# Attention and expert kernel on one core: rewoven order of the first two attention units, stacking transfers by four heads, added TensorE products, value products in two steps

### What is the reference?

```python
y  = modulated_linear(x, cond)                      # (2, 512, 128), clipped at +-256
# attention over 8 heads of depth 16; the sequence is cut in four tiles of 128,
# tile e uses the first 128 >> e channels of norm(y) for q, k, v and of the result for o
attn = softmax(q @ k.T * 128**-0.5) @ v
x1 = x + y + attn @ o_w[:m, :m].T + o_b[:m]
# mixing attention: in every row 16 heads of depth 8 attend to each other
kx = modulated_linear(x1, cond).reshape(B, N, 16, 8)
A  = softmax(einsum("bnhd,bnjd->bnhj", kx, kx) / sqrt(8))
x2 = modulated_linear(einsum("bnhj,bnjd->bnhd", A, kx), cond)
# 8 experts of width 512, the two best by gate, gelu between
out = x1 + sum_e gelu(x2 @ W1[e] + b1[e]) @ W2[e] * combine[e] + b2 terms
```

### Which lines change?

TensorE's program gets small products of a matrix of ones with itself, whose results nobody reads (`keep_busy`), at many places of the fill. Each stacking transfer is cut in two, for heads 0 to 3 and for heads 4 to 7, with a semaphore of its own for each batch and group; the channels of queries and keys are laid out so that a group's are neighbours. Maximum scores, probability scores and value products of units 0 and 1 are ordered tile by tile. Unit 1 uses PSUM bank 7 where it used bank 4. On VectorE the second batch's low parts are made one by one behind the row maxima, among the work of the first attention's end and of the mixing attention, and three of four `w1_low` stand behind `denominators(1)`. For unit 0 the value products are made in two steps of eight heads, and `mix_back` waits for each. In `start_output` the copy of x1 is a transpose pass.

```diff
+        def bank_of(u):
+            return OUTB[0] if u == 1 else SMALL
...
-            def stack(b, g):
+            def stack(b, g, i):
...
-                first = parts[:, b, 0, q_part, :]
+                first = parts[i * GROUP * DH0:(i + 1) * GROUP * DH0, b, 0, q_part, :]
...
-                stack(b, 0)
+                stack(b, 0, 0)
+                stack(b, 0, 1)
                 sp.wait_ge(s["qmid_ok"], b + 1)
-                stack(b, 2)
+                stack(b, 2, 0)
...
                 sp.wait_ge(s["kparts_ok"], b + 1)
-                stack(b, 4)
+                stack(b, 4, 0)
+                for g in range(1, PARTS):
+                    stack(b, g, 1)
...
+            def keep_busy(n, bank):
+                for _ in range(n):
+                    mm(PB[:, bank, 0:P], ones[:, :], ones[:, :], start=True, stop=True)
...
+                    if u == 0 and r % (H1 // VALUE_STEPS) == 0:
+                        pe.wait_ge(s["value_ok"], value_steps(0, t) - VALUE_STEPS + r // (H1 // VALUE_STEPS) + 1)
...
+                if u == 0 and e % EC == 0:
+                    pe.wait_ge(s["w1_ok"], e // EC + 1)
...
+            for c in range(E // EC):
+                pe.wait_ge(s["w1_high"], c + 1)
+                keep_busy(3, SMALL)
...
-            pe.wait_ge(s["st_ld0"], 16 * PARTS)
-            for h in range(GROUP + 1):
+            pe.wait_ge(s["st_ld00"], 16 * PARTS)
+            for h in range(GROUP):
                 max_scores(0, h)
+                keep_busy(1, PROBB + 1)
+            pe.wait_ge(s["st_ld01"], 16 * PARTS)
+            max_scores(0, GROUP)
+            keep_busy(1, PROBB + 1)
             max_rows(0)
-            for h in range(GROUP + 1, H0):
-                max_scores(0, h)
+            max_scores(0, 5)
+            keep_busy(1, PROBB + 1)
...
             pe.wait_ge(s["nm_ld0"], 16 * TU)
-            prob_scores(0, range(0, 4))
...
+            for n in range(5):
+                one_score(12 + n)
...
+                prob_scores(0, (n,))
+            for n in range(3):
+                one_score(17 + n)
+                prob_scores(0, (5 + n,))
+            for n in range(2):
+                one_score(20 + n)
+                values(0, 0, (n,))
...
+            values(0, 1, (2, 3))
+            keep_busy(2, PROBB + 1)
             denominators(0)
+            max_rows(2)
+            keep_busy(2, PROBB + 1)
             reciprocals(0)
-            max_rows(2)
+            keep_busy(3, PROBB + 1)
             attn_out(0)
+            keep_busy(2, PROBB + 1)
             keys(0)
...
-            prob_scores(1, range(0, 2 * H0))
-            pe.wait_ge(s["K2_ok"], 1)
+            for h in range(H0):
+                prob_scores(1, (2 * h, 2 * h + 1))
+                keep_busy(1, OUTB[0])
             values(1, 0)
...
# VectorE
-            low_parts(1, 0, 5)
-            low_parts(1, 1, 7)
             value_tiles(0, 2)
-            value_tiles(1, 6)
             w1_low(0)
...
             minus_max(2)
-            w1_low(1)
-            w1_low(2)
+            low_part(1, 0, 5)
             denominators(0)
-            w1_low(3)
-            dve.wait_ge(s["st_ld0"], 16 * PARTS)
+            middle_part(1, 0)
+            last_part(1, 0)
...
             normalise(0)
+            low_part(1, 1, 7)
             first_residual(0)
+            middle_part(1, 1)
             take_keys(0)
-            key_sums(0)
+            key_sums(0, 1)
             mix_scores(0)
+            value_tiles(1, 6)
...
             denominators(1)
+            w1_low(1)
+            w1_low(2)
+            w1_low(3)
```

More of the change, by code:

```diff
@@ L46 @@
 EC = 2
+VALUE_STEPS = 2
 def columns(*fields):
@@ L79, in build @@
         MAXB, PROBB, SMALL, HIDB, INITB, OUTB = 0, 2, 4, 5, 2, (7, 1, 7, 1, 7, 1, 7, 2)
+        SPAREB = 6
         ones = sb("ones", [P, P])
@@ L216, in key_products, with value_products @@
                                         window(tile, [[DH1, NR], [1, D]]), ALU.mult)
[L218 to L223, removed]
+        def value_products(engine, tile, first=0, count=H1):
+            w = swei[:, tile, :, first:first + count]
+            weights = bass.AP(tensor=w.tensor, offset=w.offset, ap=[list(w.ap[0]), [1, count], [H1, H1], [0, DH1]])
+            return engine.tensor_tensor(wide[:, tile, first:first + count, :].rearrange("p r (h d) -> p r h d", h=H1), weights,
+                                        window(tile, [[DH1, count], [DH1, H1], [1, DH1]], first), ALU.mult)
         def adds_on_pool(u):
@@ L232, in stages, with value_steps @@
             return c if c < U else None, v if v < U else None
+        def bank_of(u):
+            return OUTB[0] if u == 1 else SMALL
         def summed(u):
             return H1 if u == 0 else H1 // 4
+        def value_steps(u, t):
+            return VALUE_STEPS * (t + 1) if u == 0 else VALUE_STEPS * TU + (u - 1) * TU + t + 1
         def mix_bank(u):
@@ L276, in stack_all @@
                 sp.wait_ge(s["khi_ok"], b + 1)
-                stack(b, 0)
+                stack(b, 0, 0)
+                stack(b, 0, 1)
                 sp.wait_ge(s["qmid_ok"], b + 1)
-                stack(b, 2)
+                stack(b, 2, 0)
                 sp.wait_ge(s["qparts_ok"], b + 1)
-                stack(b, 5)
+                stack(b, 5, 0)
                 sp.wait_ge(s["kmid_ok"], b + 1)
-                stack(b, 1)
-                stack(b, 3)
+                stack(b, 1, 0)
+                stack(b, 3, 0)
                 sp.wait_ge(s["kparts_ok"], b + 1)
-                stack(b, 4)
+                stack(b, 4, 0)
+                for g in range(1, PARTS):
+                    stack(b, g, 1)
             def minus_max(n):
@@ L416, in _, with max_scores @@
             project(1, "v", 6)
-            def max_scores(u, h):
-                for i in range(TU):
+            def keep_busy(n, bank):
+                for _ in range(n):
+                    mm(PB[:, bank, 0:P], ones[:, :], ones[:, :], start=True, stop=True)
+            def max_scores(u, h, tiles=range(TU)):
+                for i in tiles:
                     n = (u * H0 + h) * TU + i
@@ L444, in prob_scores, with values @@
                     last.then_inc(s["sT_ps"], 1)
-            def values(u, g):
+            def values(u, g, key_tiles=range(NT)):
                 b = u // HALVES
                 pe.wait_ge(s["exp_ok"], (u * H0 + (g + 1) * GROUP) * 2)
-                for kt in range(NT):
+                for kt in key_tiles:
                     for hh in range(GROUP):
-                        last = mm(PB[PAD * hh:PAD * (hh + 1), SMALL, 0:UT], vaug[:, b * NT + kt, g * GROUP + hh, :],
+                        last = mm(PB[PAD * hh:PAD * (hh + 1), bank_of(u), 0:UT], vaug[:, b * NT + kt, g * GROUP + hh, :],
                                   pT[:, g, hh, kt, :], start=(kt == 0), stop=(kt == NT - 1), skip_group_check=True,
                                   tile_position=(0, PAD * hh))
-                last.then_inc(s["pv_ps"], 1)
+                if kt == NT - 1:
+                    last.then_inc(s["pv_ps"], 1)
             def denominators(u):
@@ L462, in denominators @@
                         at = (t * NG + g) * GROUP
-                        last = mm(PB[:, SMALL, at:at + GROUP], oraw[:, g, t * P:(t + 1) * P], late_in[:, LATE["den_pick"]], start=True, stop=True)
+                        last = mm(PB[:, bank_of(u), at:at + GROUP], oraw[:, g, t * P:(t + 1) * P], late_in[:, LATE["den_pick"]], start=True, stop=True)
                 last.then_inc(s["den_ps"], 1)
@@ L471, in reciprocals @@
                         at = g * UT + t * P
-                        last = tr(PB[:, SMALL, at:at + P], rbc[:, t, g, :], ident)
+                        last = tr(PB[:, bank_of(u), at:at + P], rbc[:, t, g, :], ident)
                 last.then_inc(s["rb_ps"], 1)
@@ L479, in attn_out @@
                     e = (u % HALVES) * TU + i
-                    rows = min(P, PAD * (D >> e) // DH0)
                     here = slice(i * P, (i + 1) * P)
-                    last = mm(PB[:, SMALL, here], late_in[0:rows, LATE["o"]][:, e * D:(e + 1) * D], onorm[0:rows, 0, here],
+                    last = mm(PB[:, bank_of(u), here], late_in[:, LATE["o"]][:, e * D:(e + 1) * D], onorm[:, 0, here],
                               start=True, stop=(e > 0))
                     if e == 0:
-                        last = mm(PB[:, SMALL, here], late_in[:, LATE["o_hi"]], onorm[:, 1, here], start=False, stop=True)
+                        last = mm(PB[:, bank_of(u), here], late_in[:, LATE["o_hi"]], onorm[:, 1, here], start=False, stop=True)
                 last.then_inc(s["ao_ps"], 1)
@@ L492, in keys @@
                 for t in range(TU):
-                    last = mm(PB[:, SMALL, t * P:(t + 1) * P], x1T[:, ucols(u, t)], wk1[:, u // HALVES, :], start=True, stop=True)
+                    last = mm(PB[:, bank_of(u), t * P:(t + 1) * P], x1T[:, ucols(u, t)], wk1[:, u // HALVES, :], start=True, stop=True)
```

(104 more changed lines are left out.)

26 lines of the change are left out of this document (15 added, 11 removed).

### Where does the old version spend its time?

How to read it: one execution, slowest core, us unless ns; L and a number is a source line. 1 busy time by engine, 2 the same in 40 slices (tenths; PEclk the granted TensorE clock), 3 DMA queues, 4 the chain that set the end, 5 groups by cost and what they waited for, 6 DMA issues and landing times.

```text
span 261.1 us, 4209 instructions
## 1 busy us (share of the span) xinstructions
PE 221.6 (85%) x1633; PEld 168.0 (64%) x1633; DVE 166.5 (64%) x341; ACT 142.0 (54%) x299; POOL 27.1 (10%) x25
## 2 busy tenths in 40 slices
PE   3978088994688888997899999889999989999995
PEld 2465012442513565685589968765998899989995
DVE  2569889667488339796962786969248787350112
ACT  4249601660185146358787564886776865665530
POOL 8310000000050000300001240000016100000000
PEclk9999655597555899999999999999999999999999
DMA  5902950000001900000000000000000000000000
GB/s 162 412 0 63 259 242 1 3 0 3 3 0 51 193 0 0 0 4 0 4 0 3 0 20 4 2 0 3 0 3 1 23 0 0 4 20 3 0 3 20
DMA packets 5297, 9.82 MB, mean 38 GB/s; under 512 B 598, under 2 KB 4254, under 8 KB 5022
## 3 DMA queue, kind: packets, MB, share of 16 engines
q1 hardware_dynamic: 5278, 9.56, 12.4%
HBM read 5.84 MB, written 0.52 MB: 24 GB/s over the span
## 4 chain that ended last, share of the span: by engine, by line
PE 51%; DVE 10%; ACT 10%; issue 2%; POOL 1%; DVEq 0%; ACTq 0%
PE PB L559 18%; PE PB L539 6%; PE PB L452 5%; PE PB L541 4%; PE PB L540 4%; DVE nmax L971 4%; ACT hT L819 3%; ACT pT L751 3%; PE PB L442 3%; PE PB L501 2%; PE PB L424 2%; POOL early L215 1%; PE PB L528 1%; PE PB L463 1%; ACT L751 1%
## 5 line engine op out<-in xcount | busy, mean ns | idle before, releaser
L819 ACT ACTIVATE hT<-PB,early_in 128x256 f32<-128x256 f32 x128 | 51.0, 474 | 30.2 <-PE PB L541 29.8
L559 PE MATMUL PB<-w,hT 128*128 128x128 f32 x512 | 63.0, 276 | 0.0
L559 PEld LDWEIGHTS PB<-w,hT 128*128 128x128 f32 x512 | 60.2, 192 | 0.4
L971 DVE TENSOR_REDUCE nmax<-PB 128x1 f32<-128x512 f32 x64 | 40.6, 685 | 12.0 <-PE PB L424 11.3
L751 ACT ACTIVATE pT<-PB 128x512 f32<-128x512 f32 x64 | 35.1, 595 | 16.5 <-PE PB L442 16.2
L539 PE MATMUL PB<-x2h,w1h 128*128 128x256 f32 x128 | 40.7, 318 | 2.4 <-ACT hT L819 1.8
L424 PE MATMUL PB<-qkst 96*128 96x512 bf16 x64 | 27.3, 470 | 10.7 <-DMA qkst<-parts 6.8
L540 PE MATMUL PB<-x2l,w1h 128*128 128x256 f32 x128 | 35.7, 279 | 0.0
L541 PE MATMUL PB<-x2h,w1l 128*128 128x256 f32 x128 | 35.7, 279 | 0.0
L1104 DVE SCALAR_TENSOR_TENSOR xT<-PB,comb,xT 128x128 f32<-128x128 f32 x48 | 14.6, 346 | 30.2 <-PE PB L559 29.9
L442 PE MATMUL PB<-qkst 99*128 99x256 bf16 x128 | 27.1, 331 | 7.4 <-ACT pT L751 7.3
(11 more groups left out here) (137 smaller groups left out, 250.4 us busy)
## 6 DMA issues: line engine op xcount, KB each, us to landing
qkst<-parts SPq DMA_DIRECT2D x12, 256.0 KB, 4.7
hT<-in_w SPq DMA_DIRECT2D x1, 2048.0 KB, 10.1
w<-in_w SPq DMA_DIRECT2D x1, 2048.0 KB
late_in<-in_late SPq DMA_DIRECT2D x1, 718.0 KB, 6.1
xT<-in_xT SPq DMA_DIRECT2D x2, 256.0 KB, 4.2
out<-xT SPq DMA_DIRECT2D x4, 128.0 KB, 1.8
early_in<-in_early SPq DMA_DIRECT2D x1, 278.5 KB, 3.6
cond_in<-in_cond SPq DMA_DIRECT2D x1, 96.5 KB, 2.4
```

The lines of the kernel that those rows point to most:

```text
L559: last = mm(PB[:, OUTB[e], t * P:(t + 1) * P], hT[:, k % RING, f, t * P:(t + 1) * P], w2[:, e, f, :], start=(f == 0), stop=(f == FT - 1))
L819: go(hT[:, k % RING, f, :], PB[:, HIDB + f // 2, (f % 2) * UT:(f % 2 + 1) * UT], ACT.Gelu_apprx_tanh, bias=early_in[:, EARLY["b1"]][:, e * ...
L971: v_.tensor_reduce(nmax[:, u, i, h:h + 1], PB[:, MAXB + n % 2, :], AX.X, ALU.max, negate=True).then_inc(s["smax_red"], 1)
```

### How long did it take before?

| what | value |
|---|---|
| median of three runs | 264.46 us |
| the profiled execution: time, span | 262.85 us, 261.1 us |
| granted TensorE clock, mean | 0.908 of full speed |
| TensorE busy (weight loads 168.0 us, overlapping) | 221.6 us, 85% |
| VectorE busy | 166.5 us, 64% |
| ScalarE busy | 142.0 us, 54% |
| GpSimd busy | 27.1 us, 10% |

### What did the forecast say?

The fill, up to 96 us, was taken as one chain over three engines, partly at half TensorE clock. Gains of 11 us, less 1 to 2 us given back, made about 10 us: 254.5 us, range 251 to 260.

### Did it help?

Faster: a run takes 2.7% less time than it did.

The changed kernel takes 256.38 us (median of four runs, 255.88 to 258.39); the kernel before took 264.08 us in the runs beside it (262.51 to 264.73). The ratio is 0.9731 with a 95% interval of 0.9663 to 0.9800: 7.7 us less. The forecast was 254.5 us, in a range of 251 to 260.

The account below looks back on a forecast made before the run.

Parts of the forecast that it names:

- First score 2.4 us earlier: Start of the fill, where TensorE waits 6.8 us for the stack: the first score needs half of the bytes, 2.4 us.
- Ordering maximum scores, probability scores and values tile by tile (weaving) takes back 3.5 us: VectorE's 32 reductions in the fill, 33.22 to 61.89 us: weaving scores takes back 3.5 of some 5 us idle.
- Reciprocals 1.3 us sooner without the two w1_low: Reciprocals at 65.04 us: they leave two w1_low behind but pay one low part and later value products, gain 1.3 us.
- Reciprocals to keys 1.5 us shorter at full clock: Small products from the reciprocals to the keys: about 1.5 us less if the added products hold the full clock.
- Probability scores 0.6 us: Probability scores in the fill: 0.6 us less if the added products hold TensorE's full clock.
- Value groups 1.7 us: Value groups, 3.62 us in unit 1 at low clock against 2.07: 1.7 us less if the full clock holds.
- The later work on VectorE falls into its waits: Low parts and w1_low, placed later on VectorE, fall into its waits; no size of its own given.
- Twelve issues for the second batch's stack give back 1 to 2 us: Second batch's stack, to land before unit 2's first score: twelve issues and the in-order mixture can lose 1 to 2 us.
- The loop is the same: Loop behind the fill: unchanged, it should simply start earlier; no gain of its own.
- The way to the slower side: Clock falls anyway, 23 added products delay real work: 10 to 12 us against 6 gained, 269 us; 0.04 for slower.

### Why the forecast held, and which of its steps failed

**The outcome.** The kernel became 7.7 us faster (264.08 to 256.38 us, ratio 0.9731, 0.9663 to 0.9800). The main cause is that TensorE keeps its full clock, 2.4 GHz, from the first reciprocals to the value groups of unit 1, where it ran at 1.2 GHz before. It needs two parts of the change together: the late `keep_busy` products, and the mixing attention's exponential behind 15 instead of 12 probability exponentials on ScalarE. From the reciprocals to x2l, the split of the mixing attention's result for unit 0, the changed kernel takes 25.2 us and the kernel before 30.7. Put into the kernel before, the two parts alone take that stretch to 26.1 us and the time down by 3.7 us; the products alone take it to 30.5 us and change the time by nothing that can be measured (ratio 0.9990, 0.9953 to 1.0027); the changed kernel without any products, which keeps the later exponential, takes that stretch in 29.2 us and 260.81 us in all. Counted from the first stacking issue, the two profiles differ by 7.6 us; what that stretch leaves of it is 2.3 us at the first score, 1.2 us at the reciprocals and 1.8 us in the loop, less 3.2 us that the woven scores cost.

**First score 2.4 us earlier: held.** From the first stacking issue to the first reduction went 10.08 us before and 7.80 after. The reason that was given, half of the bytes, fits: before, the last of six transfers of 256 KB was issued 3.5 us behind the first and needed 5.9 us to land; after, the last transfer of 128 KB that the first score needs is the seventh, issued 4.0 us behind the first (28.22 us), and it landed in 3.3 us. So the landing gave 2.6 us and the seventh issue took 0.5 us back.

**Ordering maximum scores, probability scores and values tile by tile (weaving) takes back 3.5 us: wrong, and of the wrong sign.** The forecast took VectorE's 0.68 us per reduction as the pace and the idle time around it as what the order cost. The first to the last reduction took 28.67 us before and 31.91 after. TensorE was at half clock from 36 to 59 us, and there one maximum score and one probability score take 0.85 us of its time, more than the reduction; a key tile of values between two scores makes a reduction wait 1.19 us. With TensorE's old order alone put back, all else as changed, the kernel took 254.05 us (0.9637, 0.9585 to 0.9689), 2.3 us less than the changed kernel. Its profile also had more of the full clock from 36 to 59 us (0.78 against 0.50), so not all of that need be the order itself; but in executions of nearly equal mean clock (0.939 and 0.940) it took 256.08 us against 258.39. The forecast gave the full clock to the small products behind the scores and never asked at which clock the scores would run.

**Reciprocals 1.3 us sooner without the two w1_low: held** (3.15 to 1.94 us). The reciprocals now wait 0.32 us for TensorE's denominators.

**Reciprocals to keys 1.5 us shorter at full clock: held** (6.53 to 5.02 us), and the products do most of it: 6.24 us without them.

**Probability scores 0.6 us: mis-sized, 2.2 us. Value groups 1.7 us: held.** From the keys of unit 0 to x2l the kernel lost 4.0 us, not 2.3. The value groups went from 3.62 and 2.07 us to 1.91 and 1.98. From the keys to the first value group, where the probability scores of unit 1 stand, it took 10.6 us before and 8.4 after. Without the products, all else as changed, it took 9.9 us, so 1.5 of the 2.2 us are the clock's, which the forecast priced at 0.6. The other 0.7 us come without the products, and the later exponential is the part of the change that acts there: before, ScalarE waited 0.38 us for it and spent 0.63 us on it ahead of the last four probability exponentials, and TensorE stood 0.89 us there instead of 0.20 as before the other pairs of scores, which is 0.69 us more. The forecast passed over this move. It is worth more once the clock is up: with the products but without the move the same stretch took 11.0 us, and with both, in the kernel before, 8.4. That the products could fail for this reason was not among the risks it named.

**The later work on VectorE falls into its waits: held.** From the keys to x2l it is 20.20 us in the changed kernel and 20.21 us in the kernel before with only the products and the later exponential, so moving low parts and w1_low there and making the value products in two steps neither cost nor gain anything together: x2l waits for TensorE's transposes, which start behind unit 1's denominators.

**Twelve issues for the second batch's stack give back 1 to 2 us: not seen.** They take 8.85 us from 79.17 us on, and unit 2's first score starts at 91.06 us, right behind the gate scores that stand ahead of it. When everything came 4 us earlier, with the old order of scores, that score stood as near to x2l as before (86.92 and 86.95 us; 91.06 and 91.09 us). No run showed a cost, though none had the six issues of before in the changed kernel.

**The loop is the same: wrong by 1.8 us.** The forecast passed over `start_output`, which runs on the path in every unit. With x1 copied in a transpose pass it takes 0.86 us instead of 1.46, and the lead over the kernel before grows by 0.6 us in three of the four units. Putting the old form back cost 0.9 us by the medians and 0.5 us by the ratios, with overlapping intervals, so the timed runs don't show the 1.8 us. The traces show the step: from the store of unit 0 to the next transfer of maxima go 10.20 to 10.23 us in the four kernels profiled with the transpose pass and 10.83 to 10.84 us in the four without it. Of such copies the Trainium skill, "TensorE: Matmul & The Clock Gate", section Terms, says that transpose mode is 4 times faster for FP32. As steps of the chain two copies took 0.64 us before (0.22 + 0.42, between the bias products) and 0.22 us after, a factor of 2.9; the trace agrees in direction.

**The way to the slower side**, that the clock falls all the same and the products stand in front of real work, did not come. Its price of 0.28 us for a product was the mean of one record, and a product has two; one that stood alone at full clock took 0.39 us. The 18 early products did not matter either way: without them the kernel took 256.63 us (ratio 0.9732 against 0.9731), and the clock was low over the scores with them (0.50 from 36 to 59 us) and without them (0.58).

So the total was forecast 2 us too low because two missed gains (1.7 us between the keys and x2l, 1.8 us in the loop) and a feared loss that never came (1 to 2 us) set off most of one large miss (6.7 us in the scores). That the total fell in its range was in part luck, and no proof of its steps.

**Left open:** whether weaving would pay if TensorE held its full clock over the scores; this wasn't tried.

### What carries over to other kernels?

Filler products paid here only once no other wait broke the stretch that they were to keep at full clock. Look at what every engine's queue holds ahead of the work that TensorE waits for; one exponential three places too early undid seventeen products. And before an order is made finer, price one step on each engine at the clock that this stretch really has: idle time of VectorE beside a half-clocked TensorE is not idle time that an order can take back. Last, read the small edits in a loop bound by one engine: 0.6 us in each of three units was, by the traces, a quarter of this result.

### What did the runs show of the hardware?

The granted clock stood at one of two levels, 0.50 (1.2 GHz) and 1.00 (2.4 GHz), with mixed values only where a window spans a change. The Trainium skill, "TensorE: Matmul & The Clock Gate", section "What's actually happening", describes a gate that passes half the pulses when the engine has been idle. The rows agree on the two levels. They also show a clock that stayed low over an engine that was far from idle: in the changed kernel TensorE was busy for 20.55 of the 23 us from 36 to 59 us and stayed at 0.50 throughout.

The clock can also fall inside the loop, in one execution and not in another of nearly the same instructions. These are windows of the changed kernel with the old order of scores:

```profile
198.00:202.00 4.00, 2.51 (x15) 2.51 (x16) 3.86 (x6) 3.21 (x8) 0.00 (x0) 0.80 0.00 0
202.00:206.00 4.00, 4.00 (x29) 4.00 (x29) 1.42 (x4) 1.24 (x4) 0.00 (x0) 0.77 0.02 4
```

The clock was 1.00 in the 4 us before them and in the 4 us behind. TensorE was busy for 2.51 of the 4 us in which it began to fall. That execution took 1.5 us more from x2l to the end than the changed kernel's (165.05 and 163.51 us). The changed kernel without products had such a dip as well: 0.66 from 209 to 213 us, with TensorE busy for 1.62 of the 4 us before, and 164.95 us from x2l to the end. A difference of 1 or 2 us between two profiles should therefore be read by stretches, not from the spans.
